# GPSIMD halves in four pieces, one weight block on VectorE, and 29 unread products taken out of a hand-scheduled graph network

## Chip, cores and metric

The kernel runs on one core of a Trainium2 chip, as one launch. The metric is the device time of that core in microseconds (us). The engines are named as in the profile: PE is TensorE (matmul), PEld its weight loads, DVE is VectorE, ACT is ScalarE, POOL is GpSimd, SP is SyncE, which issues most DMAs.

## What is computed

Input is x (1024 nodes x 512 features), 16384 edges (src, dst, weight) and the weights of a network of two stages. Cut to what matters here:

```python
xn = _layernorm(x)
x  = x + segment_sum(edge_weight[:, None] * (xn @ W_gnn.T)[dst], src) \
       + performer(xn)       # 2 layers: LN, q k v, kernel attention, Wo, LN, gelu MLP 512-2048-512
x  = x + moe(_layernorm(x))  # 8 experts, top 2
xn = _layernorm(x)
x  = x + gcn2(xn, src, dst) + mix(xn)
x  = x + alu(x)
```

All of it is fp32. The change touches the first stage: the two layers of the performer (here layer 0 and layer 1), and the building of the adjacency table that the first graph layer multiplies with.

## The kernel before

**Products.** Every fp32 product is made of three passes over split operands (`split_mm`, L681 to L683: high by high, high by low, low by high). So each operand exists as a high half (rounded) and a low half (the rest, value minus high half).

**Weight blocks.** Weights come in blocks of 128x2048. For each block SP loads the raw values into one of two raw buffers (`load`, which first waits in `free_raw` until the low half of the block that lay there is made), ACT makes the high half (L1282), then the low half is made by a subtract: on POOL by `lo(name)` (L2418 to L2428, one instruction of 2048 columns), or on DVE by `weight_lo(name)` (L1738 to L1742) for the names in `LO_ON_DVE` (L55), which are the up and down blocks 1 to 3 of layer 1. PE waits for the low half in `w_wait`.

**Order.** Each engine's program is written out by hand, with semaphores between them; nothing is reordered by a scheduler. A layer on PE goes: q (eight jobs), k, v, attention, wo (eight jobs), then four times an up block (eight jobs) and a down block (eight jobs, t = 0 to 7). A job is a bank of PSUM filled by twelve passes; banks are planned ahead (`job_plan`) and emptied by DVE or ACT. The jobs of a down block wait for `hidden`, a count of the low halves of the MLP's activations, which DVE makes (L1952, op_a<-G,op_a). Between the layers DVE adds a bias row to X (L1967, X<-X,rowv, eight times) and makes the layernorm (G, L1714), which PE transposes (L724) in two halves, `y_T` ahead of q and `y2_T` around the end of wo, waiting for `ln_ready`. L1728 makes the low halves of the transposed rows (op_b<-tmp,op_b), L1847 those of the attention's output.

**Unread products.** `keep_busy(n, count)` (L665 to L669) issues products of the identity with itself (128x256, each two records in the trace) into a bank whose content is overwritten before anyone reads it. It occurs in eleven places.

**The adjacency.** POOL scatters the edges in 128 columns of 128 edges. A column is two indirect DMAs with an add (`scatter(n)`, L2496 to L2510), one into table_w and one into table_c, each waiting for the DMA before it into the same table. How many columns stand between two of POOL's low halves is written out (L2516 to L2535); `scatter(EC)` at the end does what is left. Then come POOL's low halves of hg0, hg1 and of the four adjacency blocks adj0 to adj3; these are loaded from the tables by SP once the scatter is over. On DVE, `edge_batch` (L1748) makes the edge columns in eight-column batches ahead of the scatter.

Of the kernel before, what the change touches and what calls it, by code (L numbers as in the profile page):

```python
# [22 lines left out]
F32 = mybir.dt.float32  # L23
# [9 lines left out]
D = 512  # L33
# [21 lines left out]
LO_ON_DVE = [f"{kind}{DEPTH - 1}.{fb}" for fb in range(1, 4) for kind in ("up", "down")]  # L55
# [145 lines left out]
def gps_network(nc, a, out):  # L201
# [69 lines left out]
    with ExitStack() as ctx:  # L271
# [382 lines left out]
        def _(pe):  # L654
# [148 lines left out]
            for l in range(DEPTH):  # L803
                for i, (x, w) in enumerate((("q", "wq"), ("k", "wk"))):
                    if l and i == 1:
                        keep_busy(JOB[f"k{l}"], 11)
                    w_wait(f"{w}{l}")
                    for j in range(8):
                        if i == 0 and l and j == 2:
                            pe.wait_ge(ln_ready, 4 + 4 * l)  # L810
                            half_transposes(f"y_T{l}", G, 1)
                        if i == 0 and j % 4 == 0:
                            evacuated(f"y_T{l}", 4 if j == 0 else 8)
                        feature_job(JOB_AT[f"{x}{l}", j], op_b, slot_of[f"{w}{l}"] % SLOTS, j % 4, j // 4)
                        if i == 1 and j == 0:
                            head_rows("q", l, 0)
                        if i == 1 and j == 2:
                            head_columns("q", l)
                        if i == 1 and j == 4:
                            projection_job(l)  # L820
# [89 lines left out]
                for t in range(NT):  # L910
                    if t % 4 == 0:
                        pe.wait_ge(o_split, HEADS * l + HEADS - 1 + t // 4)
                    elif t == 6:
                        if l:
                            keep_busy(JOB[f"y2_T{l}"], 4)
# [3 lines left out]
                for fb in range(MLP):  # L919
                    if l and fb == 0:  # L920
                        keep_busy(JOB[f"up{l}.0"], 6)
# [9 lines left out]
                    if l == 0 and fb == 0:  # L931
                        keep_busy(JOB[f"down{l}.{fb}"], 11)
# [739 lines left out]
        def _(dve):  # L1672
# [121 lines left out]
            for l in range(DEPTH):  # L1794
# [151 lines left out]
                for fb in range(MLP):  # L1946
                    for j in range(8):
# [4 lines left out]
                        dve.tensor_tensor(op_a[:, 1, at], G[:, j, :], op_a[:, 0, at].bitcast(F32), ALU.subtract).then_inc(hidden, 1)  # L1952
                        if l == 0 and j % 2 and j < 7:
# [456 lines left out]
        def _(pool):  # L2410
# [7 lines left out]
            def lo(name):  # L2418
# [9 lines left out]
                pool.tensor_tensor(lo_at, raw[:, r % 2, :], hi_at.bitcast(F32), ALU.subtract).then_inc(lo_done, 1)  # L2428
# [85 lines left out]
            for l in range(DEPTH):  # L2514
                for name in ("wq", "wk", "wv"):
                    if name != "wq":  # L2516
                        lo(f"{name}{l}")
                    if l:
                        scatter({"wq": 4, "wk": 2, "wv": 17}[name])
# [4 lines left out]
                scatter(24 if l else 14)  # L2524
# [3 lines left out]
                lo(f"down{l}.0")  # L2528
# [125 lines left out]
```

## Time and profile before

| what | value |
|---|---|
| median of 3 runs | 1771.79 us |
| lowest, highest run | 1770.99, 1774.31 us |
| the profiled execution's own time | 1772.62 us |
| its span in the trace | 1770.9 us |
| mean granted clock of TensorE | 0.993 |
| busy: PE, DVE, ACT, POOL | 1704.5, 1078.2, 725.3, 979.0 us |

The span is what the trace shows of the profiled execution from the first to the last record; its own time is 1.7 us longer. All times inside the program below are from the span's start. A granted clock of 1.00 is TensorE's 2.4 GHz, 0.50 is 1.2 GHz.

### The profile page before, as it was taken

To read this page: it belongs to the slowest core of one execution; us is meant where nothing else is said; L and a number is where in the kernel's file an instruction comes from. 1 tells how busy PE (TensorE), PEld (TensorE's weight loads), DVE (VectorE), ACT (ScalarE), POOL (GpSimd) and SP (SyncE) were. 2 spreads that over 40 slices of the span, in tenths; PEclk is the share of its full clock that TensorE was granted. 3 is DMA by queue.
4 is the path that set the end of the run, shared out by engine and by line. 5 is a ranking of instruction groups with operands and counts; after the bars stand their busy time and mean duration, and the time that the engine had idled before them with its cause. 6 is when DMAs were issued, how large, how long until landed. Compare 5 with 4: busy or idle time off the path is not lost.

```text
span 1770.9 us, 20816 instructions
## 1 busy us (share of the span) xinstructions
PE 1704.5 (96%) x8257; PEld 1360.1 (77%) x8257; DVE 1078.2 (61%) x1657; ACT 725.3 (41%) x966; POOL 979.0 (55%) x528
## 2 busy tenths in 40 slices
PE   7999999999899999999999999999999999999997
PEld 6877678888777668888878787877878778888873
DVE  7789877999877978443275433343332576433376
ACT  4636554332554654332412656555564221211112
POOL 3448322567778887776504767667676452333312
PEclk9999999999999999999999999999999999999998
DMA  8952121554332222432416877777774602121001
GB/s 294 252 142 25 1 75 36 132 122 98 80 53 25 1 1 49 96 48 48 152 57 231 295 252 257 258 249 267 252 258 168 199 7 67 54 71 54 18 1 48
DMA packets 147664, 212.11 MB, mean 120 GB/s; under 512 B 43724, under 2 KB 60336, under 8 KB 147472
## 3 DMA queue, kind: packets, MB, share of 16 engines
q1 hardware_dynamic: 98464, 176.96, 30.6%
q0 software_dynamic: 43984, 18.84, 8.7%
q10 hardware_dynamic: 5120, 14.99, 2.5%
q8 instruction: 66, 1.08, 0.2%
q14 instruction: 30, 0.25, 0.0%
HBM read 186.69 MB, written 30.08 MB: 122 GB/s over the span
## 4 chain that ended last, share of the span: by engine, by line
PE 70%; DVE 11%; POOL 8%; DMA 4%; issue 4%; ACT 3%; SPq 0%; DVEq 0%; ACTq 0%; POOLq 0%
PE PS L681 21%; PE PS L683 20%; PE PS L682 20%; POOL table_w L2510 3%; POOL table_c L2510 3%; PE PS L880 2%; DMA table_w<-edge_add,edge_ix 2%; PE PS L724 1%; DVE rden L1924 1%; POOL slots_x L2548 1%; POOL W L2428 1%; DVE h_op L2150 1%; PE PS L889 1%; DMA table_c<-edge_add,edge_ix 1%; ACT W L1536 1%
## 5 line engine op out<-in xcount | busy, mean ns | idle before, releaser
L2428 POOL TENSOR_TENSOR W<-raw,W 128x2048 fp32r<-128x2048 f32 x34 | 162.4, 4778 | 259.7 <-ACT W L1282 259.7
L2510 POOL DMA_INDIRECT table_w<-edge_add,edge_ix x128 | 208.9, 1632 | 98.6 <-DMA table_w<-edge_add,edge_ix 57.2
L2510 POOL DMA_INDIRECT table_c<-edge_add,edge_ix x128 | 210.7, 1646 | 73.4 <-DMA table_c<-edge_add,edge_ix 35.2
L681 PE MATMUL PS<-op_b,W 128*128 128x512 f32 x576 | 226.0, 392 | 1.3 <-issue 0.9
L682 PE MATMUL PS<-op_b,W 128*128 128x512 f32 x576 | 224.5, 390 | 0.0
L683 PE MATMUL PS<-op_b,W 128*128 128x512 f32 x576 | 224.5, 390 | 0.0
L681 PE MATMUL PS<-W,op_a 128*128 128x512 f32 x480 | 188.9, 394 | 6.1 <-POOL W L2428 2.9
L683 PE MATMUL PS<-W,op_a 128*128 128x512 f32 x480 | 187.9, 391 | 0.0
L682 PE MATMUL PS<-W,op_a 128*128 128x512 f32 x480 | 187.9, 391 | 0.0
L2553 POOL TENSOR_TENSOR W<-raw,W 128x2048 fp32r<-128x2048 f32 x30 | 143.4, 4792 | 44.4 <-ACT W L1536 44.4
L1282 ACT ACTIVATE W<-raw 128x2048 fp32r<-128x2048 f32 x40 | 77.0, 1927 | 156.1 <-PE PS L683 121.0
L681 PEld LDWEIGHTS PS<-op_b,W 128*128 128x128 f32 x576 | 108.2, 188 | 25.7 <-issue 2.9
L683 PEld LDWEIGHTS PS<-op_b,W 128*128 128x128 f32 x576 | 108.2, 188 | 22.6
L682 PEld LDWEIGHTS PS<-op_b,W 128*128 128x128 f32 x576 | 108.2, 188 | 22.1
L1471 ACT ACTIVATE G<-PS,colv 128x512 f32<-128x512 f32 x64 | 44.2, 691 | 172.3 <-PE PS L683 172.2
L681 PEld LDWEIGHTS PS<-W,op_a 128*128 128x128 f32 x480 | 90.9, 189 | 27.0 <-POOL W L2428 3.8
L681 PE MATMUL PS<-W,x_op 128*128 128x512 f32 x248 | 98.9, 399 | 7.8 <-DVE x_op L2140 6.0
L683 PEld LDWEIGHTS PS<-W,op_a 128*128 128x128 f32 x480 | 90.6, 189 | 18.9
L682 PEld LDWEIGHTS PS<-W,op_a 128*128 128x128 f32 x480 | 90.7, 189 | 18.6
L2140 DVE TENSOR_TENSOR x_op<-PS,x_op 128x512 fp32r<-128x512 f32 x21 | 13.9, 688 | 146.3 <-ACT x_op L1543 146.3
L1536 ACT ACTIVATE W<-raw 128x2048 fp32r<-128x2048 f32 x46 | 87.9, 1914 | 27.8 <-DMA raw<-in_L_ffn_w_dram 18.5
L683 PE MATMUL PS<-W,x_op 128*128 128x512 f32 x248 | 96.8, 390 | 0.0
(438 smaller groups left out, 3911.1 us busy)
## 6 DMA issues: line engine op xcount, KB each, us to landing
raw<-in_L_ffn_w_dram SPq DMA_DIRECT2D x46, 1024.0 KB, 5.6
raw_e<-in_L_ffn_w_dram SPq DMA_DIRECT2D x22, 1024.0 KB, 5.8
raw_v<-in_L_ffn_w_dram SPq DMA_DIRECT2D x22, 1024.0 KB, 5.1
raw<-in_L_mix_W_dram SPq DMA_DIRECT2D x16, 1024.0 KB, 5.5
raw<-table_c SPq DMA_DIRECT2D x10, 1024.0 KB, 5.2
key_row<-key_dram SPq DMA_DIRECT2D x32, 256.0 KB, 4.1
w_row<-in_edge_weight_dram SPq DMA_DIRECT2D x32, 256.0 KB, 5.1
table_w<-zero POOLq DMA_DIRECT2D x4, 1024.0 KB, 12.4
```

The lines of the kernel that those rows point to most:

```text
L681: pe.matmul(ps, lhs_hi, rhs_hi, start=start, stop=False)
L682: pe.matmul(ps, lhs_hi, rhs_lo, start=False, stop=False)
L683: return pe.matmul(ps, lhs_lo, rhs_hi, start=False, stop=stop)
L724: mm = pe.transpose(bank(n)[:, q * P:(q + 1) * P], src[:, 4 * c + q, j * P:(j + 1) * P], ident[:, :])
L880: mm = pe.matmul(bank(n)[:, (2 * h + mh) * VW:(2 * h + mh + 1) * VW], kd[:, h, t, mh * P:(mh + 1) * P], V[:, t, 2 * hp + h, :], start=(t = ...
L889: mm = pe.transpose(bank(n)[:, q * P:(q + 1) * P], G[:, t, q * P:(q + 1) * P], ident[:, :])
L1282: act.activation(W[:, s % SLOTS, 0, :], raw[:, raw_no[name] % 2, :], ACT.Copy).then_inc(hi_done, 1)
L1471: act.activation(G[:, j, :], bank(n), ACT.Gelu, bias=colv[:, l, 24 + m:25 + m])
L1536: act.activation(ring_w[b % RING][:, 0, :], ring_raw[b % RING], ACT.Copy).then_inc(block_hi, 1)
L2428: pool.tensor_tensor(lo_at, raw[:, r % 2, :], hi_at.bitcast(F32), ALU.subtract).then_inc(lo_done, 1)
L2510: pool.indirect_dma_start(out=tb, out_offset=bass.IndirectOffsetOnAxis(ap=edge_ix[:, i, c:c + 1].bitcast(U32), axis=0), in_=edge_add[:, i, ...
L2553: pool.tensor_tensor(ring_w[b % RING][:, 1, :], ring_raw[b % RING], ring_w[b % RING][:, 0, :].bitcast(F32), ALU.subtract)\
```

## The change

Four edits. (1) `lo` on POOL makes each block in NK = 4 pieces of 512 columns, and the last piece signals. (2) The low half of layer 1's first down block moves from POOL to DVE, between the second and the third low half of the first up block's activations. (3) In layer 1 POOL's columns ahead of lo(wk1) go from 4 to 2 in their group and those ahead of lo(up1.0) from 24 to 20, so that six columns are done later. (4) `keep_busy` goes at three places (k of layer 1: 11 products, y2_T of layer 1: 4, first up block of layer 1: 6) and shrinks from 11 to 3 at layer 0's first down block: 29 products in all.

```diff
-LO_ON_DVE = [f"{kind}{DEPTH - 1}.{fb}" for fb in range(1, 4) for kind in ("up", "down")]
+LO_ON_DVE = [f"{kind}{DEPTH - 1}.{fb}" for fb in range(MLP) for kind in ("up", "down") if (kind, fb) != ("up", 0)]
...
                 for i, (x, w) in enumerate((("q", "wq"), ("k", "wk"))):
-                    if l and i == 1:
-                        keep_busy(JOB[f"k{l}"], 11)
                     w_wait(f"{w}{l}")
...
                     elif t == 6:
-                        if l:
-                            keep_busy(JOB[f"y2_T{l}"], 4)
                         pe.wait_ge(ln_ready, 5 + 4 * l)
...
                 for fb in range(MLP):
-                    if l and fb == 0:
-                        keep_busy(JOB[f"up{l}.0"], 6)
                     w_wait(f"up{l}.{fb}")
...
                     if l == 0 and fb == 0:
-                        keep_busy(JOB[f"down{l}.{fb}"], 11)
+                        keep_busy(JOB[f"down{l}.{fb}"], 3)
...
                         dve.tensor_tensor(op_a[:, 1, at], G[:, j, :], op_a[:, 0, at].bitcast(F32), ALU.subtract).then_inc(hidden, 1)
+                        if l and fb == 0 and j == 1:
+                            weight_lo(f"down{l}.0")
...
-                pool.tensor_tensor(lo_at, raw[:, r % 2, :], hi_at.bitcast(F32), ALU.subtract).then_inc(lo_done, 1)
+                for k in range(NK):
+                    at = slice(k * D, (k + 1) * D)
+                    ins = pool.tensor_tensor(lo_at[:, at], raw[:, r % 2, at], hi_at[:, at].bitcast(F32), ALU.subtract)
+                ins.then_inc(lo_done, 1)
...
-                        scatter({"wq": 4, "wk": 2, "wv": 17}[name])
+                        scatter({"wq": 2, "wk": 2, "wv": 17}[name])
...
-                scatter(24 if l else 14)
+                scatter(20 if l else 14)
                 lo(f"up{l}.0")
                 if l:
                     scatter(6)
-                lo(f"down{l}.0")
+                else:
+                    lo(f"down{l}.0")
```

On PE, where wo of layer 1 ends and the first up block begins, the order before was (L669 is an unread product, L724 a transpose, op_a the attention's output, op_b the transposed rows):

```order
L683 MATMUL PS<-W,op_a 128x512
L669 MATMUL PS<-ident 128x256 x4
L724 MATMUL PS<-ident,G 128x128 x16
L681 MATMUL PS<-W,op_a 128x512
...
L683 MATMUL PS<-W,op_a 128x512
L669 MATMUL PS<-ident 128x256 x6
L681 MATMUL PS<-op_b,W 128x512
```

and is now:

```order
L683 MATMUL PS<-W,op_a 128x512
L724 MATMUL PS<-ident,G 128x128 x16
L681 MATMUL PS<-W,op_a 128x512
...
L683 MATMUL PS<-W,op_a 128x512
L681 MATMUL PS<-op_b,W 128x512
```

Both groups of unread products are gone and nothing else stands in another place.

On DVE, at the first MLP block of layer 1, the order before was (L1728 the low halves of the transposed rows, L1952 the activations' low halves, L1958 the addition of the loaded input rows to X, L1742 `weight_lo`):

```order
L1728 TENSOR_TENSOR op_b<-tmp,op_b 128x512 x2
L1952 TENSOR_TENSOR op_a<-G,op_a 128x512 x4
L1958 TENSOR_TENSOR X<-X,raw 128x2048
L1952 TENSOR_TENSOR op_a<-G,op_a 128x512 x4
L1958 TENSOR_TENSOR X<-X,raw 128x2048
L1742 TENSOR_TENSOR W<-raw,W 128x2048
```

and is now (six lines of the file fewer above it at L1722 to L1946, four at L1954):

```order
L1722 TENSOR_TENSOR op_b<-tmp,op_b 128x512 x2
L1946 TENSOR_TENSOR op_a<-G,op_a 128x512 x2
L1736 TENSOR_TENSOR W<-raw,W 128x2048
L1946 TENSOR_TENSOR op_a<-G,op_a 128x512 x2
L1954 TENSOR_TENSOR X<-X,raw 128x2048
L1946 TENSOR_TENSOR op_a<-G,op_a 128x512 x4
L1954 TENSOR_TENSOR X<-X,raw 128x2048
L1736 TENSOR_TENSOR W<-raw,W 128x2048
```

The first L1736 is the moved block: it stands ahead of the third activation low half, and ahead of the row addition that frees a raw buffer.

## Rows read from the trace of the kernel before

**Rows 1.** The page: busy time, share of the span and instructions of each engine.
```profile
PE 1704.5 (96%) x8257; PEld 1360.1 (77%) x8257; DVE 1078.2 (61%) x1657; ACT 725.3 (41%) x966; POOL 979.0 (55%) x528
```

**Rows 2.** PE timeline: start, us, instruction xcount, [idle before, releaser].
```profile
307.70 0.50 PE L681 MATMUL PS<-W,op_a 128*128 128x512 f32 x1 [1.07 <-DVE op_a L1952]
...
449.06 0.47 PE L724 MATMUL PS<-ident,G 128*128 128x128 f32 x1 [5.07 <-DVE G L1714]
...
482.10 4.91 PE L669 MATMUL PS<-ident 128*128 128x256 f32 x22
486.67 0.58 PE L681 MATMUL PS<-op_b,W 128*128 128x512 f32 x1
...
664.22 0.47 PE L681 MATMUL PS<-W,op_a 128*128 128x512 f32 x1 [2.90 <-POOL W L2428]
...
691.24 2.75 PE L669 MATMUL PS<-ident 128*128 128x256 f32 x12
694.88 0.47 PE L681 MATMUL PS<-op_b,W 128*128 128x512 f32 x1 [0.89 <-issue]
```

**Rows 3.** DVE timeline, the same columns.
```profile
429.62 9.79 DVE L1967 TENSOR_TENSOR X<-X,rowv 128x512 f32<-128x512 f32 x7
...
661.07 3.05 DVE L1847 TENSOR_TENSOR op_a<-o_mul,op_a 128x512 fp32r<-128x512 f32 x1 [0.70 <-ACT op_a L1419]
...
688.34 6.44 DVE L1728 TENSOR_TENSOR op_b<-tmp,op_b 128x512 fp32r<-128x512 f32 x2
...
721.94 0.69 DVE L1952 TENSOR_TENSOR op_a<-G,op_a 128x512 fp32r<-128x512 f32 x1 [9.86 <-ACT op_a L1472]
...
728.27 2.29 DVE L1742 TENSOR_TENSOR W<-raw,W 128x2048 fp32r<-128x2048 f32 x1
...
983.44 4.56 DVE L2132 TENSOR_TENSOR W<-raw_e,W 128x2048 fp32r<-128x2048 f32 x1
```

**Rows 4.** POOL timeline, low halves of weight blocks, the same columns.
```profile
433.65 5.20 POOL L2428 TENSOR_TENSOR W<-raw,W 128x2048 fp32r<-128x2048 f32 x1
...
472.54 4.62 POOL L2428 TENSOR_TENSOR W<-raw,W 128x2048 fp32r<-128x2048 f32 x1 [0.72 <-ACT W L1282]
...
658.45 5.11 POOL L2428 TENSOR_TENSOR W<-raw,W 128x2048 fp32r<-128x2048 f32 x1
...
688.45 5.17 POOL L2428 TENSOR_TENSOR W<-raw,W 128x2048 fp32r<-128x2048 f32 x1
...
985.79 6.65 POOL L2553 TENSOR_TENSOR w_g<-raw_v,w_g 128x2048 fp32r<-128x2048 f32 x1
```

**Rows 5.** Windows behind two PE waits; the number ahead of the last two is the granted clock.
```profile
449.06:453.77 4.71, 4.71 (x20) 4.47 (x20) 4.54 (x9) 3.48 (x6) 3.19 (x3) 0.51 0.21 19
664.22:669.33 5.11, 5.11 (x15) 4.03 (x16) 4.31 (x3) 1.11 (x2) 2.89 (x2) 0.67 0.71 209
```

**Rows 6.** POOL groups, whole span: busy, mean ns | idle before. Narrow subtracts of another stage.
```profile
L2575 POOL TENSOR_TENSOR raw<-raw,scaled_ident 128x128 f32<-128x128 f32 x16 | 6.9, 461 | 0.3
```

**Rows 7.** POOL groups: 24 columns from 563 to 658, then 35 from 663.6 to 833.
```profile
L2510 POOL DMA_INDIRECT table_w<-edge_add,edge_ix x24 | 37.8, 1576 | 11.9 <-issue 6.0 <-DMA table_w<-edge_add,edge_ix 5.8
L2510 POOL DMA_INDIRECT table_c<-edge_add,edge_ix x24 | 37.7, 1572 | 8.0 <-issue 6.7 <-DMA table_c<-edge_add,edge_ix 1.3
...
L2510 POOL DMA_INDIRECT table_c<-edge_add,edge_ix x35 | 62.5, 1786 | 21.5 <-DMA table_c<-edge_add,edge_ix 10.1 <-issue 9.1 <-DMA table_w<-edge_add,edge_ix 2.3
L2510 POOL DMA_INDIRECT table_w<-edge_add,edge_ix x35 | 58.9, 1682 | 21.3 <-DMA table_w<-edge_add,edge_ix 12.6 <-issue 8.7
```

**Rows 8.** End of the scatter: POOL's hg halves, SP's load of adj0, PE's first use.
```profile
852.48 9.19 POOL L2428 TENSOR_TENSOR op_b<-raw,op_b 128x2048 fp32r<-128x2048 f32 x2 [20.12 <-ACT op_b L1489]
...
857.13 0.36 SPq L566 DMA_DIRECT2D raw<-table_w  x1
...
870.89 0.39 PE L681 MATMUL PS<-op_b,W 128*128 128x512 f32 x1
```

**Rows 9.** ACT timeline: the high half of up1.0.
```profile
649.38 2.01 ACT L1282 ACTIVATE W<-raw 128x2048 fp32r<-128x2048 f32 x1
```

## The prediction, made before the changed kernel was timed

> **What bounds the kernel now.** I read the page first [rows 1]: PE is busy 1704.5 of 1770.9 us. So time can only be won where PE waits, where it runs at a low clock, or where its work is of no use. Next came PE's timeline around layer 1 [rows 2]. It shows three kinds of loss: waits (5.07 us at 449.06, 2.90 at 664.22, 1.07 at 307.70, 0.89 at 694.88), slow stretches behind the two long waits [rows 5], and unread products that hold PE for 4.57 us (482.10 to 486.67) and from 691.24 on. Last I followed the waits to DVE [rows 3] and laid DVE's long instructions over POOL's low halves [rows 4].
>
> The overlap is the key. A DVE subtract of 128x512 with both inputs in SBUF takes 0.69 us where POOL does no low half (721.94), yet two took 6.44 at 688.34 beside POOL's 5.17 at 688.45, one took 3.05 at 661.07 beside 5.11 at 658.45, and seven adds took 9.79 at 429.62 beside 5.20 at 433.65. DVE stood still until POOL's instruction had ended. At 983.44 it is seen who goes next: a DVE subtract of 2048 columns (2.29 when free, 728.27) took 4.56 and ended at 988.00, and POOL's low half issued at 985.79 took 6.65, about 2 us more than its usual 4.6. So DVE waited for the low half before, got in between two of them, and POOL waited. Pieces of 512 should therefore let DVE in after one piece.
>
> **Price of a piece.** A 128-column subtract on POOL takes 0.46 us [rows 6], a 2048-column one 4.62 (472.54). The line through both gives 2.17 ns a column, so 512 columns take 0.46 + 384 x 0.00217 = 1.29 us and a block in four about 5.2, some 0.5 us more (with no DVE instruction in between). The bounds are 0 (back to back issue hides it) and 3 x 0.46 = 1.4 us a block; I take 0.4, near the line. Where PE does not wait for POOL this costs nothing.
>
> **Part by part, in order of time.**
>
> (a) *Layer 0's first down block, 11 products to 3.* One product is 4.57 / 11 = 0.415 us [rows 2], so 3.32 us go. But the job t = 4 already waited 1.07 us at 307.70 for DVE's activation halves. If these come no earlier, the wait grows by what was taken out. POOL's pieces let DVE in earlier here: the bounds are -3.32 - 1.07 = -4.4 (all of DVE's stall goes) and +2.3 for a fall of the clock behind the longer wait, as in [rows 5], plus 1.1 for pieces, together +3.4. I take 0: about half of the stall goes, and the rest of the gap costs clock.
>
> (b) *The layernorm between the layers, wait of 5.07 us at 449.06.* PE waits for G. DVE's adds ahead of it took 9.79 for seven; six ran at about 0.6 and the seventh stood behind lo(wq1). Free, seven take about 4.9 (0.69 each at most), which frees 4.9 to 5.0 us. With pieces, POOL also comes to lo(wq1) some 2 us later (five blocks ahead of it at 0.4 each), when most adds are done. The wait nearly vanishes: -4.7. Behind the old wait PE ran 4.71 us at 0.51 of its clock [rows 5]; 4.71 x 0.49 = 2.3 us of that were lost and come back. Sum -7.0; bounds 0 (DVE never gets in) and -7.4 (all of 5.07 and 2.3).
>
> (c) *k of layer 1, 11 products.* -4.57 us [rows 2], if lo(wk1) is ready. It ended at 472.54 + 4.62 = 477.16, PE will want it at 482.10 - 7.0 = 475.1. Two columns of 4 us fewer stand ahead of it, less 2 us for earlier pieces, so it ends near 472. Bounds -4.57 and -2.5 (columns moved, but POOL late).
>
> (d) *wo of layer 1, wait of 2.90 at 664.22.* The releaser is named as POOL, but the DVE subtract at 661.07 ended at 664.11, 0.1 before PE went on, and was 3.05 - 0.69 = 2.36 too long because of lo(up1.0) (658.45 to 663.56). lo(up1.0) now stands behind six columns fewer and needs its high half, which ended at 651.39 [rows 9], 639.8 after the 11.6 us of (b) and (c). It moves to about 640 to 645, where the subtract at 661.07 - 11.6 = 649.5 is past it. -2.36, and the 5.11 us at 0.67 [rows 5] lost 5.11 x 0.33 = 1.69: together -4.05. Bounds 0 and -4.6 (with all of 2.90).
>
> (e) *y2_T of layer 1, 4 products.* 4 x 0.415 = -1.66; nothing waited behind them. Bounds 0 and -1.7.
>
> (f) *First up block of layer 1, 6 products.* From 691.24 to 694.88 are 3.64 us, 2.49 of products and 0.89 of wait. They covered DVE's 6.44 at 688.34 (needed before the first job), blocked by lo(down1.0). With that block on DVE itself, the two subtracts take 1.4 and end near 689.8, before 691.24. -3.64; bounds -2.5 and -3.64.
>
> (g) *lo(down1.0) on DVE.* 2.29 us (728.27) [rows 3] in front of the third activation half. DVE had idled 9.86 us before the activation halves (721.94); the same idle covers it. What is late next: the row addition behind it, which frees a raw buffer, so SP's next weight load slips by 0.8 to 1.5 us. That load is done a block ahead. If the cover were gone it would cost its 2.29. I take 0.
>
> (h) *Six columns later.* Between 563 and 658 a column costs (37.8 + 37.7 + 11.9 + 8.0) / 24 = 3.98 us, between 664 and 833 (62.5 + 58.9 + 21.5 + 21.3) / 35 = 4.69 [rows 7], where weight loads run beside them; the excess, 35 x 0.71 = 25 us, belongs to the loads and not to the columns. Now 41 columns follow lo(up1.0), from about 645: 645 + 41 x 3.98 + 25 = 833. What came next, POOL's halves of hg, started at 852.48 after 20.12 us of idle [rows 8], and everything on PE comes 19.9 us earlier, so the idle shrinks to about nothing: 852.48 - 19.9 = 832.6. It is a tie. Loss 0.4 plus 0.6 for the pieces ahead of adj0: +1.0. Bounds 0 and +4 (a quarter of the excess more).
>
> Sum: 0 - 7.0 - 4.57 - 4.05 - 1.66 - 3.64 + 0 + 1.0 = -19.9. The profiled execution's own time was 1772.6, which gives 1752.7; it stood 0.8 above the median of the runs, so 1752 in median terms.
>
> **A rule against it.** The 688.34 row started 0.11 us before POOL's 688.45 and still stood still [rows 3, 4]. The Trainium skill (SBUF — State Buffer, "SBUF: two separate sides") says the shared VectorE and GpSimd port pair is an exclusive lock, held by whichever instruction starts first for the whole instruction while the other fully blocks. By that rule a waiting DVE instruction enters at the end of a piece and the sum is 1752. By the 688.34 row POOL can win although it came second, and (b) gives nothing: 1759, or worse as in rival 1.
>
> **Rivals.**
>
> 1. *The pieces go out back to back and DVE gets in only after the last* (for: 688.34; against: 983.44, where DVE got in between two low halves). Then (b) gives 0, (a) +3.4, the products at (c) and (e) and the move of the blocks in (d) and (f) stay: +3.4 - 4.57 - 4.05 - 1.66 - 3.64 + 1.0 = -9.5, so 1762. Chance 0.18.
>
> 2. *The clock.* Unread products also keep PE busy. The clock stood at 0.51 and 0.67 behind the waits of 5.07 and 2.90 [rows 5]. If remaining waits at (a), (b), (c) and (f) let it fall three times for 2.3 us, 6.9 us come back: 1759. Against: after the change no wait of that length is left but at (a). The Trainium skill (TensorE: Matmul & The Clock Gate, "What's actually happening") says that the array is throttled by default and activity releases it, which speaks against taking out products. Chance 0.10.
>
> 3. *Slower: the scatter becomes the bound.* SP's load of adj0 went out at 857.13 [rows 8], after the last column; with PE 19.9 earlier it is due at 837. If the columns crowd with loads and cost c each, they end at 645 + 41c. From c = (837 + 19.9 - 645) / 41 = 5.2 on, PE waits for adj0 longer than all else has won. For: columns already rose from 3.98 to 4.69 beside loads. Against: that rise is 18%, and this asks for another 10%. At 5.4 the end is 866, PE loses 29, the time is 1772 + 9 = 1781. Chance 0.05.
>
> 4. *No change.* What is won in layer 1 is waited for at the adjacency: c = 5.0 to 5.2 gives back 13 to 20 us, 1765 to 1772, part of which is no change. Chance 0.07.
>
> **How the numbers follow.** My forecast has 0.60, the rivals 0.18, 0.10, 0.05 and 0.07. The likeliest gives 1752. Downwards the range takes (a) at -4.4, (b) at -7.4 and (h) at 0: 1746. Upwards it takes in rivals 1 and 2: 1763. A measurement of this kernel can tell about 0.2%, 3.5 us, from no change. The forecast, rivals 1 and 2 are faster by more; with part of rival 4 this makes 0.88 faster, 0.07 same and 0.05 slower.
>
> **What would show it.** Right: four POOL rows of about 1.3 us for each block; the adds of X ahead of the second layer's layernorm take under 6 us for seven and PE's wait for G is under 1 us with the clock near 1.00 behind it; no PE wait over 0.6 us in wo of layer 1; PE goes straight from q to k and from wo to the first up block; DVE's two L1722 subtracts together near 1.4 us; POOL idle ahead of the hg halves near 0. Wrong: a DVE instruction that stands still for several pieces in a row (rival 1), granted clock near 0.5 behind short waits (rival 2), or a PE wait ahead of the first adjacency product (rivals 3 and 4). A gain at layer 0's first down block beyond 1 us would show (a) too cautious.

## The result, and the profile after

The changed kernel took 1763.18 us (median of 5 runs, 1760.28 to 1766.62), the kernel before beside it 1774.31 (5 runs, 1770.99 to 1778.14): a ratio of 0.994, 95% interval 0.9919 to 0.9962. That is 11.1 us less, where the forecast was 19.9 less. The forecast had the sign right, but 1763.18 lies just outside its range, and the gain is little more than half of what was summed up. The profiled execution took 1762.89 us, with a span of 1761.1.

The page's busy times of the changed kernel:

```profile
PE 1694.3 (96%) x8199; PEld 1349.6 (77%) x8199; DVE 1061.1 (60%) x1658; ACT 725.3 (41%) x966; POOL 997.1 (57%) x632
```

PE has 58 records fewer, two for each of the 29 products, and 10.2 us less of busy time. POOL has 104 instructions and 18 us more [rows 1]. PE's timeline of the changed kernel, at the places of the forecast:

```profile
306.79 0.80 PE L681 MATMUL PS<-W,op_a 128*128 128x512 f32 x1 [3.14 <-DVE op_a L1946]
...
449.71 0.48 PE L724 MATMUL PS<-ident,G 128*128 128x128 f32 x1 [5.13 <-DVE G L1708]
...
482.03 0.39 PE L683 MATMUL PS<-op_b,W 128*128 128x512 f32 x1
482.26 0.39 PE L681 MATMUL PS<-op_b,W 128*128 128x512 f32 x1
...
657.24 0.47 PE L681 MATMUL PS<-W,op_a 128*128 128x512 f32 x1 [0.54 <-issue]
...
680.64 0.39 PE L683 MATMUL PS<-W,op_a 128*128 128x512 f32 x1
680.87 0.39 PE L681 MATMUL PS<-op_b,W 128*128 128x512 f32 x1
...
857.91 0.47 PE L681 MATMUL PS<-op_b,W 128*128 128x512 f32 x1 [1.03 <-POOL W L2426]
```

Against [rows 2]: the wait of 2.90 in wo of layer 1 is 0.54, PE goes from q to k (482.03 to 482.26) and from wo to the first up block (680.64 to 680.87) with no gap, but the wait for G at the end of layer 0 is still there, 5.13 us. Laying the same product of both traces side by side gives the forecast's terms one by one (us; the step is the change of the difference from one place to the next):

| place | before | after | difference | step | forecast |
|---|---|---|---|---|---|
| ahead of (a) | 290.58 | 291.06 | +0.5 | +0.5 | - |
| behind (a), layer 0's first down block | 309.42 | 309.94 | +0.5 | 0.0 | 0 |
| behind (b), the layernorm and its slow clock | 453.77 | 453.97 | +0.2 | -0.3 | -7.0 |
| (c) first product of k | 486.67 | 482.26 | -4.4 | -4.6 | -4.57 |
| (d) wo, behind the slow clock | 668.54 | 660.06 | -8.5 | -4.1 | -4.05 |
| (e) y2_T | 684.00 | 673.67 | -10.3 | -1.8 | -1.66 |
| (f) first up block | 694.88 | 680.87 | -14.0 | -3.7 | -3.64 |
| (h) first adjacency product | 870.89 | 857.91 | -13.0 | +1.0 | +1.0 |
| last product | 1762.85 | 1753.10 | -9.7 | +3.2 | 0 |

One term is missing, (b): 6.7 of the 6.9 us between -19.9 and -13.0. The 0.5 us ahead of (a) were there by 140 us, ahead of everything that was forecast. The 3.2 us behind the adjacency lie in stages that the change leaves alone; 3.0 of them come in the last 45 us, where the clock was at half for longer in this execution. The windows of the changed kernel, the granted clock ahead of the last two numbers:

```profile
306.80:310.20 3.40, 3.40 (x8) 2.70 (x9) 3.33 (x6) 0.00 (x0) 3.06 (x2) 0.53 0.13 0
449.60:454.30 4.70, 4.59 (x21) 4.43 (x22) 4.53 (x10) 3.36 (x5) 4.03 (x3) 0.60 0.44 78
657.24:662.00 4.76, 4.76 (x21) 3.95 (x22) 3.96 (x3) 0.77 (x2) 3.42 (x3) 1.00 0.12 2
674.00:681.00 7.00, 7.00 (x40) 6.05 (x39) 6.83 (x12) 4.13 (x6) 5.79 (x4) 1.00 0.24 1
1722.00:1730.00 8.00, 8.00 (x16) 4.25 (x15) 3.42 (x6) 1.38 (x2) 2.27 (x2) 0.50 0.00 0
```

The clock fell behind the waits of 3.14 and 5.13 us, and stayed full where products were taken out and nothing waited (657 and 674). In the last stage the kernel before had 0.74 over 1734 to 1740.

Why is (b) still there? First the eighth add in DVE's timeline of the changed kernel, then POOL beside it (the pieces in narrow windows, so that they stand apart):

```profile
434.42 6.52 DVE L1963 TENSOR_TENSOR X<-X,rowv 128x512 f32<-128x512 f32 x1
```

```profile
433.22 2.12 POOL L2509 DMA_INDIRECT table_c<-edge_add,edge_ix  x1 [0.30 <-issue]
434.77 1.89 POOL L2426 TENSOR_TENSOR W<-raw,W 128x512 fp32r<-128x512 f32 x1
...
437.26 3.12 POOL L2426 TENSOR_TENSOR W<-raw,W 128x512 fp32r<-128x512 f32 x2
```

The eighth add began at 434.42, before POOL's first piece at 434.77, and ended at 440.94, behind the last piece (437.26 + 3.12 = 440.38). It stood for all four pieces. Two things mark them: the first piece begins before the scatter DMA ahead of it has ended (433.22 + 2.12 = 435.34), and each piece is recorded with 1.9 us though they begin 1.24 us apart, so each is under way before the one ahead of it has ended. Then DVE's timeline at layer 0's first down block, where eight pieces ran from 293.50 on:

```profile
296.95 1.78 DVE L1746 TENSOR_TENSOR picked<-key_row,keycols 128x512 f32<-128x512 f32 x1
298.77 1.67 DVE L1747 TENSOR_TENSOR picked<-picked,order 128x512 f32<-128x512 f32 x1
300.36 1.77 DVE L1748 TENSOR_TENSOR picked<-picked,w_row 128x512 f32<-128x512 f32 x1
```

```profile
293.50 12.69 POOL L2426 TENSOR_TENSOR W<-raw,W 128x512 fp32r<-128x512 f32 x8 [35.60 <-ACT W L1276]
```

Here each DVE instruction takes about 1.7 us in place of 0.69: it stands for the rest of one piece and gets in, and POOL's eight pieces take 12.7 us. So there are two cases, four pieces or one. At 293.50 POOL came from rest (35.60 us idle) and DVE began during the pieces; at 434.77 POOL came straight from a DMA and DVE began before. Which of the two differences decides, the experiments had to tell.

### The profile page after: what moved, and what is told of

It is laid out like the page before. It is cut to its first block, busy times and chain, and to the rows that moved or that the text cites. A ratio compares the mean times of both kernels' runs of the same rounds, so it can differ in the third digit from the quotient of the medians.

```text
span 1761.1 us, 20805 instructions
## 1 busy us (share of the span) xinstructions
PE 1694.3 (96%) x8199; PEld 1349.6 (77%) x8199; DVE 1061.1 (60%) x1658; ACT 725.3 (41%) x966; POOL 997.1 (57%) x632
## 4 chain that ended last, share of the span: by engine, by line
PE 64%; DVE 16%; POOL 7%; DMA 6%; ACT 4%; issue 3%; SPq 0%; DVEq 0%; ACTq 0%; POOLq 0%
PE PS L681 18%; PE PS L683 17%; PE PS L682 17%; POOL table_w L2509 3%; PE PS L878 3%; POOL table_c L2509 3%; DVE rden L1918 2%; DMA table_w<-edge_add,edge_ix 2%; DMA table_c<-edge_add,edge_ix 2%; PE PS L887 1%; PE PS L839 1%; PE PS L724 1%; DMA w_row<-in_edge_weight_dram 1%; PE PS L900 1%; DVE h_op L2146 1%
## 5 line engine op out<-in xcount | busy, mean ns | idle before, releaser
L2426 POOL TENSOR_TENSOR W<-raw,W 128x512 fp32r<-128x512 f32 x132 | 176.3, 1458 | 257.4 <-ACT W L1276 257.3
L2553 POOL TENSOR_TENSOR W<-raw,W 128x2048 fp32r<-128x2048 f32 x30 | 143.4, 4794 | 44.3 <-ACT W L1530 44.3
```

Of the source, the lines that this page charges most:

```text
L2426: ins = pool.tensor_tensor(lo_at[:, at], raw[:, r % 2, at], hi_at[:, at].bitcast(F32), ALU.subtract)
L2553: pool.tensor_tensor(ring_w[b % RING][:, 1, :], ring_raw[b % RING], ring_w[b % RING][:, 0, :].bitcast(F32), ALU.subtract)\
```

## Experiments

I began with theory A: what DVE began ahead of the first of several back-to-back pieces stands for all of them. Rival B: the order at the start alone decides, with gaps between the pieces or not. Theory C came out of the traces of e7 and e8. Besides these, each part of the change was undone by itself. A kernel's time is its median; the ratios are to the kernel before on the same chip. Executions of one changed kernel spread by 2 to 13 us, so a difference is read from kernels on the same chip, and its place from the trace.

| kernel | chip | us | ratio to the kernel before (95%) |
|---|---|---|---|
| e1_linked | 11 | 1759.16 | 0.9920 (0.9888 to 0.9951) |
| e2_wq1_late | 11 | 1761.55 | 0.9922 (0.9893 to 0.9950) |
| e3_one_piece | 11 | 1759.88 | 0.9920 (0.9891 to 0.9950) |
| e4_keep11 | 11 | 1760.48 | 0.9919 (0.9889 to 0.9949) |
| after_again | 15 | 1763.34 | 0.9937 (0.9922 to 0.9952) |
| e5_rows_wait | 15 | 1756.28 | 0.9900 (0.9884 to 0.9915) |
| e6_down_pool | 15 | 1768.35 | 0.9954 (0.9937 to 0.9971) |
| e7_scatter_back | 15 | 1762.99 | 0.9934 (0.9920 to 0.9948) |
| e8_wait_scatter_back | 9 | 1764.93 | 0.9962 (0.9946 to 0.9978) |
| e9_wait_one_piece | 9 | 1757.75 | 0.9919 (0.9898 to 0.9940) |
| e10_wait_keep11 | 9 | 1754.37 | 0.9903 (0.9880 to 0.9925) |
| e11_products_only | 9 | 1773.49 | 0.9997 (0.9977 to 1.0018) |
| e12_gap_ahead | 3 | 1756.19 | 0.9907 (0.9884 to 0.9930) |
| e13_gap_wait_keep11 | 3 | 1752.40 | 0.9884 (0.9861 to 0.9907) |
| e14_wait_again | 3 | 1757.11 | 0.9909 (0.9886 to 0.9933) |

**e1_linked: a gap behind each piece.**

```diff
                     ins = pool.tensor_tensor(lo_at[:, at], raw[:, r % 2, at], ...)
+                    if k + 1 < NK:
+                        link(ins)
                 ins.then_inc(lo_done, 1)
```

> The changed kernel, with each of a block's first three pieces on GpSimd followed by a wait for its own end. Theory A (a VectorE add that starts just before the first piece stands for all four because the pieces are issued into each other, 1.24 us apart while each is recorded with 1.88, so that GpSimd never lets go): with a gap behind each piece the add at the end of layer 0 stands for one piece, about 1.3 to 2 us in place of 6.5; TensorE's wait for the layernorm falls from 5.1 us to under 1.5 and the slow clock behind it goes; about 6 us less than the changed kernel, so 1755 to 1758 where that has 1763. Rival B (whoever comes second waits for the whole queue, gaps or not): the add still takes about 6.5 us, the wait stays at 5.1, time 1763 to 1765, as each block becomes a little longer.

DVE, POOL and PE in their timelines of this kernel:

```profile
428.52 8.17 DVE L1963 TENSOR_TENSOR X<-X,rowv 128x512 f32<-128x512 f32 x8
...
432.19 2.81 DVE L1963 TENSOR_TENSOR X<-X,rowv 128x512 f32<-128x512 f32 x1
...
432.53 6.69 POOL L2426 TENSOR_TENSOR W<-raw,W 128x512 fp32r<-128x512 f32 x4
...
445.46 0.33 PE L724 MATMUL PS<-ident,G 128*128 128x128 f32 x1 [2.56 <-DVE G L1708]
```

The seventh add again began before the first piece, at 432.19, and now took 2.81 us, not 6.5. Rival B falls: with a gap DVE gets in behind the first piece. The eighth add then stood for one more piece (the eight took 8.17 us, where 4.9 is free), so the wait is 2.56 us and not under 1.5.

**e2_wq1_late: the same pieces, one scatter column later.**

```diff
+                            scatter(1)
                             lo("wq1")
+                            scatter(2)
+                            continue
                         scatter(4 if l ...
```

> The changed kernel, with the low half of wq of layer 1 one scatter column later on GpSimd. If VectorE's long add is only a matter of when GpSimd's first piece starts, the eight adds take about 5 us in place of 10.7, the layernorm's G comes 4 to 5.5 us earlier, the wait of 5.1 us falls under 2 and the slow clock behind it goes, 4 to 7 us less: 1756 to 1759. If the wait has another cause (ScalarE, the banks), the wait stays and the time is 1763. A third way: G's own four instructions now meet the pieces and each waits for one, which leaves a wait of 2 to 4 us.

The third way came, and harder than expected. DVE and PE of this kernel:

```profile
432.37 4.90 DVE L1963 TENSOR_TENSOR X<-X,rowv 128x512 f32<-128x512 f32 x8
...
444.07 6.46 DVE L1708 TENSOR_SCALAR G<-X,mv,rstd 128x512 f32<-128x512 f32 x1
...
452.24 0.48 PE L724 MATMUL PS<-ident,G 128*128 128x128 f32 x1 [5.49 <-DVE G L1708]
```

The eight adds are free (4.90 us), as they were to be, and then the first instruction of G itself, which began 0.64 us before the pieces, stands for all four. The wait only changed its cause.

**e3_one_piece and e4_keep11: no pieces; eleven products again.**

```diff
-                for k in range(NK):
-                    at = slice(k * D, (k + 1) * D)
-                    ins = pool.tensor_tensor(lo_at[:, at], ...)
-                ins.then_inc(lo_done, 1)
+                pool.tensor_tensor(lo_at, raw[:, r % 2, :], hi_at.bitcast(F32), ALU.subtract).then_inc(lo_done, 1)
```

```diff
-                        keep_busy(JOB[f"down{l}.{fb}"], 3)
+                        keep_busy(JOB[f"down{l}.{fb}"], 11)
```

> The changed kernel without its first part: GpSimd makes each low half in one instruction again. If the pieces brought nothing but the earlier activation half of layer 0's first down block (about 1 us there), the time is 1763 to 1765. If they brought more (the attention and first up block of layer 1, which I put down to the moved blocks), it is 1768 or more: the wait in wo of layer 1 or ahead of its first up block would be back. If pieces cost more than they bring, it is 1760 or less.

> The changed kernel with eleven unread products ahead of layer 0's first down block again in place of three. TensorE waited 3.1 us there for VectorE's activation half and ran 3.4 us at half clock behind it, and the eight products were worth 3.3 us. With them the wait falls under 0.6 us and the clock stays: nothing lost, 0.5 to 1.5 us less, 1761.5 to 1763. If TensorE's clock has nothing to do with the wait, the time is 0 to 1 us more.

These two, meant for (a), told more of (b). In both profiled executions the low half of wq began behind the adds (6.4 us after their start in e3 and 5.8 in e4, against 4.6 in the changed kernel and 4.0 in the kernel before), all eight adds took 4.9 us, and PE had no wait for G. So the place is a matter of phase: the adds last 4.9 us, and POOL's first piece falls just inside or just outside. Because this hides what they were made for, both were run again as e9 and e10. e4 shows one thing more, where won time ends: PE, 4.3 us earlier than in the changed kernel's trace, waited 2.71 us for POOL at the first adjacency product, in place of 1.03.

**e5_rows_wait: POOL waits for the adds.**

```diff
                         for t in range(NT):
                             ins = dve.tensor_tensor(X[:, t, :], X[:, t, :], rowv[...], ALU.add)
-                        link(ins)
+                        if l:
+                            link(ins)
+                        else:
+                            ins.then_inc(rows_added, 1)
+                            dve.wait_ge(rows_added, 1)
...
+                            pool.wait_ge(rows_added, 1)
                             lo("wq1")
```

> The changed kernel, in which GpSimd waits for the end of VectorE's eight bias adds at the end of layer 0 before it makes the low half of wq of layer 1 (0 to 1 us of delay for GpSimd). Theory A (the last add, started 0.36 us before the first piece, stood for all four pieces, and nothing else holds the layernorm): each add takes 0.69 in every execution, TensorE's wait for G falls from 5.1 to under 1 us; G's own instructions begin 6.8 us after the adds and the pieces end 5.2 after them, so they do not meet. 5 us and some of the slow clock are won at this place, and up to 2.7 of them are waited for again at the first adjacency block: 2 to 6 us less than the changed kernel of the same chip. Rival (the place is a lottery that the changed kernel mostly wins): the changed kernel again has no wait there either and the two times are the same within 1 us.

> The changed kernel itself once more, on this chip, as the measure for the other three. If the wait of 5.1 us at the end of layer 0 is a matter of phase (GpSimd's first piece began only 0.36 us after the last add), its profiled execution shows the wait again or not, while the wait of 3.1 us at layer 0's first down block and the wait of 1.0 us at the first adjacency block stay. 0.6 to 0.8% under the kernel before.

DVE, POOL and PE of e5_rows_wait, then PE of after_again:

```profile
431.86 4.94 DVE L1964 TENSOR_TENSOR X<-X,rowv 128x512 f32<-128x512 f32 x8
...
436.89 5.04 POOL L2431 TENSOR_TENSOR W<-raw,W 128x512 fp32r<-128x512 f32 x4 [1.65 <-DVE X L1964]
...
445.85 0.39 PE L684 MATMUL PS<-W,op_a 128*128 128x512 f32 x1
446.08 0.27 PE L725 MATMUL PS<-ident,G 128*128 128x128 f32 x1
```

```profile
PE PS L724 <- DVE G L1708: 5.5, 1, 5.5
PE PS L681 <- DVE op_a L1946: 3.1, 1, 3.1
PE PS L681 <- POOL W L2426: 1.5, 1, 1.5
```

The wait for G is gone (PE goes on at 446.08 with no gap), and the time is 7.1 us below the changed kernel of the same chip, more than the 2 to 6 expected: nothing was waited for again at the first adjacency product (no such wait is left in this trace). The changed kernel's second profiled execution shows the wait again. This is the size that the forecast gave to (b), 7.0 (laid beside the trace of the kernel before, PE gains 7.5 us here), and with it the whole comes to 1756.28 against 1774.81, 18.5 us.

**e6_down_pool: the first down block of layer 1 on POOL again.**

```diff
-LO_ON_DVE = [f"{kind}{DEPTH - 1}.{fb}" for fb in range(MLP) for kind in ("up", "down") if (kind, fb) != ("up", 0)]
+LO_ON_DVE = [f"{kind}{DEPTH - 1}.{fb}" for fb in range(1, 4) for kind in ("up", "down")]
...
-                        if l and fb == 0 and j == 1:
-                            weight_lo(f"down{l}.0")
...
-                else:
-                    lo(f"down{l}.0")
+                lo(f"down{l}.0")
```

> The changed kernel without its second part: the first down block of layer 1 has its low half on GpSimd again, in four pieces. Theory A: as in the kernel before, VectorE's pair of transposed low halves starts 0.1 to 0.7 us before the first piece, where it would stand for all four (6 us in place of 1.4), and with no unread products ahead of the first up block TensorE waits 2.5 to 4 us there, with up to 1.7 us of slow clock behind it: 2.5 to 5.5 us more than the changed kernel. Rival (pieces let VectorE in after one, or the two do not meet): TensorE waits under 1 us there and the times are the same.

DVE, POOL and PE of this kernel, then a window behind the wait:

```profile
677.92 7.33 DVE L1722 TENSOR_TENSOR op_b<-tmp,op_b 128x512 fp32r<-128x512 f32 x2
...
678.54 5.56 POOL L2424 TENSOR_TENSOR W<-raw,W 128x512 fp32r<-128x512 f32 x4
...
687.41 0.77 PE L681 MATMUL PS<-op_b,W 128*128 128x512 f32 x1 [4.98 <-issue]
```

```profile
687.41:693.10 5.69, 5.69 (x14) 4.43 (x15) 4.91 (x11) 1.77 (x3) 3.61 (x3) 0.50 0.44 96
```

5.0 us more than the changed kernel: the pieces do not help this pair, and without unread products PE stands 4.98 us and runs at half clock behind it. "issue" is only the profile's word for it; the pair of 7.33 us ended at 685.25, and what follows it on DVE is what PE needs.

**e7_scatter_back and e8_wait_scatter_back: the six columns as before.**

```diff
-                        scatter({"wq": 2, "wk": 2, "wv": 17}[name])
+                        scatter({"wq": 4, "wk": 2, "wv": 17}[name])
...
-                scatter(20 if l else 14)
+                scatter(24 if l else 14)
```

> The changed kernel without its third part: six more scatter columns ahead of the low half of the first up block of layer 1, two of them ahead of lo(wk1). Theory: lo(wk1) comes 8 us later than 472.7, while TensorE wants it at 482 now that the unread products are gone: it ends at 485.8, a wait of 3 to 4 us ahead of k; and the low half of the first up block comes 20 to 24 us later, beside the attention's output (o_mul), where VectorE stands: a wait of 2 to 4 us in wo. The end of the scatter stays or comes 1 us earlier. Together 4 to 8 us more than the changed kernel. Rival (the columns' place does not matter): the same time within 1 us.

> The changed kernel with GpSimd's wait for the bias adds (as in e5_rows_wait), and without its third part, the six later scatter columns. Theory: TensorE waits 3 to 6 us for the low half of wk ahead of k or for the attention's halves in wo of layer 1, as the one profile of e7_scatter_back showed (5.3 us), and with the wait at the end of layer 0 gone nothing hides it: 4 to 7 us more than e5_rows_wait, a ratio of 0.992 to 0.994 to the kernel before. Rival (the columns' place is worth nothing, as the medians of e7_scatter_back and after_again say): as e5_rows_wait, 0.990.

e7 has the changed kernel's time (1762.99 and 1763.34). Its one trace, of its slowest execution, shows a wait of 5.3 us in wo that the changed kernel has not; the other executions must have lost less, and what they did is open. e8 answers with the wait at (b) out of the way. PE of e8, then DVE and POOL in wo:

```profile
479.50 0.80 PE L682 MATMUL PS<-op_b,W 128*128 128x512 f32 x1 [3.92 <-POOL W L2431]
...
676.49 0.48 PE L725 MATMUL PS<-ident,G 128*128 128x128 f32 x1 [3.08 <-DVE G L1709]
```

```profile
661.49 6.05 DVE L1842 TENSOR_TENSOR op_a<-o_mul,op_a 128x512 fp32r<-128x512 f32 x1 [0.70 <-ACT op_a L1414]
...
660.35 1.57 POOL L2514 DMA_INDIRECT table_c<-edge_add,edge_ix  x1 [0.30 <-issue]
661.36 5.62 POOL L2431 TENSOR_TENSOR W<-raw,W 128x512 fp32r<-128x512 f32 x4
```

The low half of wk is 3.92 us late for k, and that of the first up block meets the attention's last subtract. e8 takes 7.2 us more than e9 and 10.6 more than e10, both on its chip. So the six columns are worth some 7 us or more, but only together with the cure of (b): as long as PE waits 5 us for G, POOL has 5 us more for wk. In e7, which had that wait, PE went into k without one and had there all that (c) gives, 4.8 us.

And here theory A falls. The subtract at 661.49 began 0.13 us *behind* the first piece, and e7 has one that began 0.56 us behind it:

```profile
658.27 5.50 DVE L1841 TENSOR_TENSOR op_a<-o_mul,op_a 128x512 fp32r<-128x512 f32 x1 [0.69 <-ACT op_a L1413]
...
656.71 1.57 POOL L2509 DMA_INDIRECT table_c<-edge_add,edge_ix  x1 [0.30 <-issue]
657.71 5.49 POOL L2426 TENSOR_TENSOR W<-raw,W 128x512 fp32r<-128x512 f32 x4
```

Both stood for all four pieces. What they share with the add at 434.42 is the DMA: 656.71 + 1.57 = 658.28, and the pieces began at 657.71, before it had ended. That is theory C: a run of pieces that begins behind something unfinished on POOL never lets DVE in, and a run that begins from rest does. The changed kernel's own trace has both cases at nearly the same distance behind a first piece:

```profile
54.63 6.02 DVE L1747 TENSOR_TENSOR picked<-picked,order 128x512 f32<-128x512 f32 x1
...
333.61 1.78 DVE L1748 TENSOR_TENSOR picked<-picked,w_row 128x512 f32<-128x512 f32 x1
...
333.53 5.51 POOL L2426 TENSOR_TENSOR W<-raw,W 128x512 fp32r<-128x512 f32 x4 [9.78 <-ACT W L1276]
```

The first began 0.04 us behind a piece that began at 54.59, before the DMA issue ahead of it had ended at 55.04, and stood for four. The second began 0.08 us behind a piece that came from rest, and stood for one.

**e9_wait_one_piece and e10_wait_keep11: pieces and products at (a), with (b) cured.** The edits are those of e5 with those of e3 or of e4.

> The changed kernel with GpSimd's wait for the bias adds, and without its first part: each low half in one instruction. Theory: without pieces TensorE's wait at layer 0's first down block grows from 3.1 to 4.4 us with a fall of the clock behind it, 1 to 3 us, and nothing else changes on the path: 1 to 3 us more than e5_rows_wait. If the pieces matter in layer 1 too, 4 us or more. If they only cost, 0 to 2 us less.

> The changed kernel with GpSimd's wait for the bias adds, and eleven unread products again at layer 0's first down block. TensorE waits 3.1 us there with three products, and the eight take 3.3: the wait goes and the program is no longer for them, and the slow clock behind the wait (3.4 us at half, 1.7 lost) goes too where it occurs: 0 to 1.7 us less than e5_rows_wait. If the products do not hold the clock, 0 to 0.5 more.

PE's one wait of over 1 us between 240 and 900 in e9:

```profile
PE PS L682 <- DVE op_a L1947: 4.5, 1, 4.5
```

In e9 the wait at layer 0's first down block is 4.5 us, against 3.1 in e5, as expected, and no other is new: the pieces bring 1.4 us of wait there, and its ratio of 0.9919 stands a little above e5's 0.9900, within the intervals. e10 has no wait over 1 us left between 240 and 900; its trace ends 2.8 us before that of e5, and its 1754.37 is 3.4 below e9 on the same chip. Against e5, on another chip, the ratios (0.9903 and 0.9900) tell no difference. Laid beside the trace of the kernel before, PE gains 1.4 us over (a) in e10 and loses 0.2 in e5, where the clock behind the wait stood at 0.72 (308.30 to 311.70). So the eight products cut at this place won nothing; they filled a wait.

**e11_products_only: the kernel before without the 29 products.**

```diff
-                    if l and i == 1:
-                        keep_busy(JOB[f"k{l}"], 11)
...
-                            keep_busy(JOB[f"y2_T{l}"], 4)
...
-                        keep_busy(JOB[f"up{l}.0"], 6)
...
-                        keep_busy(JOB[f"down{l}.{fb}"], 11)
+                        keep_busy(JOB[f"down{l}.{fb}"], 3)
```

> The kernel before with nothing but the 29 unread products taken out (parts one to three undone). Theory (the products at k are free to go; those at layer 0's first down block and at the first up block of layer 1 cover stalls of VectorE that only the other parts take away): 4.6 at k and 1.7 at y2_T are won, at the first down block the wait grows by the 3.3 that go and clock is lost, at the first up block a wait takes their place: 2 to 7 us less than the kernel before, against 11 for the whole change. Rival (the whole gain is the products, 29 x 0.415 = 12 us): 11 to 12 us less.

No gain at all, a ratio of 0.9997, less than the theory gave. PE of this kernel:

```profile
309.63 0.80 PE L681 MATMUL PS<-W,op_a 128*128 128x512 f32 x1 [4.54 <-DVE op_a L1946]
...
485.17 0.80 PE L681 MATMUL PS<-op_b,W 128*128 128x512 f32 x1 [5.82 <-POOL W L2422]
...
705.57 0.80 PE L681 MATMUL PS<-op_b,W 128*128 128x512 f32 x1 [3.89 <-DVE op_b L1722]
```

Waits stand where products were or soon behind them: 4.54 at the first down block, 5.82 at k for the low half of wk (this execution had no wait at (b), so PE came early and wk was late), 3.89 within the first up block. The rival, that the products themselves are the gain, falls. The products at k were not free to go, as I had thought: they are free when two columns fewer stand ahead of wk.

**e12_gap_ahead, e13_gap_wait_keep11, e14_wait_again: rest ahead of the first piece.**

```diff
+                link(pool.memset(pool_gap[:, :], 0.0))
                 for k in range(NK):
                     at = slice(k * D, (k + 1) * D)
                     ins = pool.tensor_tensor(lo_at[:, at], raw[:, r % 2, at], ...)
```

e13 has this, the edit of e5 and eleven products as in e4; e14 is e5 again.

> The changed kernel, with a one-column memset and a wait for its end on GpSimd ahead of the first piece of each block, and the four pieces back to back as they were. In the traces so far a VectorE instruction stood for all four pieces where the first piece began before the scatter DMA ahead of it had ended (records overlap by 0.45 to 0.57 us, pieces recorded with 1.9), also where it began 0.13 to 0.56 us after the first piece, and for one piece where GpSimd had been idle. Theory C (a run of pieces that begins behind something unfinished never lets go; one that begins from rest does): with the gap ahead no VectorE instruction stands for four pieces any more, at 351 and 394 they take 1 to 2.7 us in place of 6.3, TensorE's wait for G is 0 to 3 us, and the time 3 to 6 us less than the changed kernel, a ratio of 0.990 to 0.992. Theory A (what began ahead of the first piece stands for all): they still take 6 us, the time stays.

> The changed kernel with the gap ahead of each block, GpSimd's wait for the bias adds, and eleven unread products at layer 0's first down block: all that has helped. No wait of TensorE over 1.2 us between 240 and 900; as e10_wait_keep11, 0.988 to 0.990 to the kernel before, under the changed kernel by 6 to 9 us.

> e5_rows_wait once more, beside the other two on one chip. By theory C its 0.990 comes from the adds and the pieces no longer meeting, so it lies within 2 us of e13_gap_wait_keep11, above it by what the products at the first down block fill, and 0 to 3 us below e12_gap_ahead.

DVE and POOL of e12 where the changed kernel had stood 6.3 us, at 351:

```profile
353.67 1.81 DVE L1748 TENSOR_TENSOR picked<-picked,order 128x512 f32<-128x512 f32 x1
...
351.88 1.57 POOL L2511 DMA_INDIRECT table_c<-edge_add,edge_ix  x1 [0.30 <-issue]
352.85 0.71 POOL L2425 MEMSET pool_gap<- 128x1 f32 x1
353.64 5.94 POOL L2428 TENSOR_TENSOR W<-raw,W 128x512 fp32r<-128x512 f32 x4
```

The memset now takes the overlap with the DMA (352.85 against 353.45), the pieces begin from rest, and DVE's instruction takes 1.81 us; in the whole trace of e12 no DVE instruction that is free in 0.7 us or less takes over 1.9 beside these pieces. So rest ahead of the first piece is what lets DVE in: with it DVE stood for one piece also where it began 0.03 to 0.64 us behind a first piece, the distances at which it stood for all four in the changed kernel (0.04), e8 (0.13) and e7 (0.56). That a run behind something unfinished *never* lets DVE in is too strong: in e10 such a run of eight pieces began at 56.61, DVE got in behind the third piece (58.42, 3.01 us), and its next instruction stood for the five that were left (61.46, 6.65 us). What inside POOL makes the difference, no run here shows. At the end of layer 0 the low half of wq began behind the adds in this execution, so that place alone would not have told it. e12 lies 0.9 us below e14, less than the spread: the gap ahead of all blocks does about as well as POOL's wait ahead of one. e13, all that helped, is the fastest kernel of the study, 1752.40 against 1771.26 before, 4.7 us below e14 (expected within 2). Of its PE waits between 240 and 900 one is left over 1.2 us, and that is the adjacency:

```profile
PE PS L683 <- POOL W L2433: 3.1, 1, 3.1
```

## Why the prediction was wrong

- **What failed is term (b), in two of its sentences.** That pieces of 512 "let DVE in after one piece" is true only where POOL comes to them from rest; lo(wq1) follows a scatter DMA, and the eighth add stood 6.5 us for all four. And "POOL comes to lo(wq1) some 2 us later" was mis-sized: it came 0.5 us later against the adds (4.57 us after their start, 4.03 before), because POOL waits for its own scatter DMAs in between and these waits took up the longer blocks (1.46 us at 421.19, where the kernel before had 2.72 at 420.74). Half a us more and all adds would have been free, as in e5 (5.03). The price of (b) was right: 7.1 us in e5 for 7.0 on paper.
- The row that should have warned me stood in the prediction: 688.34 began 0.11 us before POOL's instruction and lost [rows 3, 4]. I took it for a rival of 0.18 and the row at 983.44 for the rule. Both rows are right, for the two cases: the low halves at 433.65 and 688.45 [rows 4] began before the scatter DMAs ahead of them had ended (432.64 + 1.57 and 687.11 + 1.92), while the run beside 983.44 had begun at 976.68 after 8.08 us of rest.
- Rival 1 (1762) came close to the time, in part by luck: DVE stood for all pieces at (b) but not at (a), where it alternated and (a) gave 0.0 and not +3.4. The 3.2 us lost behind the adjacency, which no part of the forecast had, stand in that term's place.
- On the lock, the Trainium skill (SBUF — State Buffer, "SBUF: two separate sides") lets the instruction that starts first keep the port pair. The add at 434.42 started first by its record and stood until 440.94; there the measurement decides, and it speaks against that. That the other one blocks until the first instruction has ended agrees with the DVE rows at 296.95 to 300.36, which stood for the rest of one piece.
- (c), (d), (e), (f) and (h) came as summed, within 0.2 us each. (c) had a condition, "if lo(wk1) is ready", and the runs show what it takes: without the two columns moved the products are free to go only as long as PE waits at (b) (e7), and a wait of 3.92 or 5.82 us takes their place once it does not (e8, e11). (f) rests on the block's move (e6, 5.0 us). (h) is luck in part: the forecast had the scatter end and POOL's halves of hg begin at 832.6, and they began at 840.05. PE was 6.7 us late by (b) as well, so that the tie and its +1.0 stayed.
- (g) cost nothing: e5 and e10 show no wait behind it.
- Rival 2, the clock: where products went and no wait came, the clock stayed at 1.00 (657, 674). Where a wait of 3.14 us came, at (a), it fell to 0.53. It need not: in after_again the same wait of 3.14 us left it at 1.00 (307.28 to 310.70), and (a) gave -1.4.
- Rivals 3 and 4: the adjacency took 1.0 us back, no more. With PE still earlier its wait was 0 in e5, 2.7 in e4 and 3.1 in e13, so it is the next thing that anything won ahead of it may be waited for.

## What to carry to other kernels

Cutting one engine's long instruction in pieces lets another engine in only if the pieces do not queue into each other: look in the trace whether the records of neighbours overlap, and put one short instruction with a wait ahead of the run where they do. Unread products that fill a wait cost nothing and bring nothing when taken out alone (e11: 0.9997); first find the work that is late behind them. Where two hand-set programs meet within half a us of each other, forecast both outcomes; a shift of 0.5 us here decided over 7.

## Unexpected in the hardware

Whether DVE gets in between POOL's pieces hung on what POOL did before them: 5.5 to 6.7 us for an instruction of 0.69 where the run began inside the last 0.56 us of a scatter DMA (6.73 in e6), at most 1.8 where it began from rest, also where DVE began at the same point of a piece (0.4 to 0.6 us behind its start, 658.27 in e7 and 300.36 in the changed kernel). Back-to-back pieces of 128x512 take 1.24 us each, so a block in four takes 5.0 us against 4.6 in one, and 5.6 as recorded where it begins before a scatter DMA has ended, with a DVE instruction standing beside it (434.77) or without (486.83). And executions of one program spread more than its parts are worth: the kernel before ran from 1765.6 to 1786.4 us on one chip (chip 11). The meeting at (b), which falls out either way (e3 and e4 against the changed kernel), is likely a part of that.
